# Phase memory: centring folded into the first weights, angle in turns, scans and retrieval in token halves

**Profiler page.** One profiled execution on the slowest core, in us unless ns is written; L12 is line 12 of the kernel. 1 busy time (PEld: TensorE's weight loads), 2 busy tenths in 40 slices (PEclk: granted clock), 3 DMA queues, 4 the chain that ended last, 5 costly groups with the idle time before them and its releaser, 6 DMA issues. The chain is left out here.

```text
span 556.7 us, 6487 instructions; the slowest of 8 cores (547.2 to 556.7 us)
## 1 busy us (share of the span) xinstructions
PE 474.1 (85%) x2143; PEld 281.0 (50%) x2143; DVE 331.2 (60%) x622; ACT 290.4 (52%) x478; POOL 174.9 (31%) x153
## 2 busy tenths in 40 slices
PE   4867789987999997999696999999967898767796
PEld 2446456644523323578465753433334666534586
DVE  4771559936657721587254557566116889784476
ACT  3344646542367764555345567567534655533555
POOL 1570439932000000386300000000004889470065
PEclk9679979997579998999997569999997999996999
DMA  5730034110000000270200000000036642100054
GB/s 128 205 119 0 0 78 119 33 39 0 0 1 0 2 0 1 28 196 7 91 1 1 1 1 1 0 1 0 2 87 235 152 108 81 63 1 1 1 112 70
DMA packets 13681, 27.33 MB, mean 49 GB/s; under 512 B 1824, under 2 KB 4520, under 8 KB 13520
## 3 DMA queue, kind: packets, MB, share of 16 engines
q1 hardware_dynamic: 13648, 26.91, 18.2%
HBM read 26.69 MB, written 0.22 MB: 48 GB/s over the span
## 5 line engine op out<-in xcount | busy, mean ns | idle before, releaser
L1318 DVE TENSOR_REDUCE peak<-ps 128x1 f32<-128x512 f32 (+3 forms) x152 | 96.9, 679 | 61.4 <-PE ps L1061 61.4
L528 POOL TENSOR_TENSOR hl<-hw,hh 128x512 fp32r<-128x512 f32 (+1 forms) x76 | 105.2, 1406 | 49.0 <-ACT hh L430 49.0
L1229 ACT ACTIVATE probs<-ps 128x1024 f32<-128x1024 f32 (+1 forms) x76 | 76.6, 1013 | 42.9 <-PE ps L1095 42.1
L1114 PE MATMUL ps<-probs,spread 128*32 128x512 f32 (+3 forms) x384 | 85.2, 551 | 1.4 <-issue 1.3
L264 POOL TENSOR_TENSOR w_lo<-raw_weights,w_hi 128x768 fp32r<-128x768 f32 x13 | 23.8, 1839 | 161.0 <-DVE w_hi L251 159.8
L430 ACT ACTIVATE hh<-hw 128x512 fp32r<-128x512 f32 (+1 forms) x80 | 45.7, 572 | 47.8 <-DVE hw L493 46.5
L493 DVE TENSOR_TENSOR hw<-hw,row_ring 128x512 f32<-128x512 f32 (+1 forms) x60 | 58.6, 976 | 5.2 <-DMA row_ring<-expert_rows 3.3
L1061 PE MATMUL ps<-keys,queries 32*128 32x512 f32 (+3 forms) x192 | 55.7, 474 | 3.6 <-DVE peak L1318 3.6
L481 DVE TENSOR_TENSOR hw<-sg,u_ps 128x512 f32<-128x512 f32 (+1 forms) x80 | 48.3, 607 | 10.4 <-PE u_ps L364 5.8
L410 ACT ACTIVATE sg<-g_ps 128x512 f32<-128x512 f32 (+1 forms) x80 | 42.2, 530 | 12.3 <-PE g_ps L364 11.5
L1095 PEld LDWEIGHTS ps<-queries,keys 32*128 32x128 f32 (+1 forms) x192 | 19.0, 217 | 57.3 <-issue 37.0
(11 more groups left out here) (280 smaller groups left out, 806.6 us busy)
## 6 DMA issues: line engine op xcount, KB each, us to landing
row_ring<-expert_rows SPq DMA_DIRECT2D x37, 256.0 KB, 3.9
raw_weights<-in_mlp SPq DMA_DIRECT2D x20, 384.0 KB, 8.5
row_ring<-expert_rows SPq DMA_DIRECT2D x17, 128.0 KB, 4.7
mats_levels<-in_mats_levels SPq DMA_DIRECT2D x1, 1216.0 KB, 6.3
mats_mixing<-in_mats_mixing SPq DMA_DIRECT2D x1, 832.0 KB, 4.3
mats_first<-in_mats_first SPq DMA_DIRECT2D x1, 768.0 KB, 4.6
row_ring<-expert_rows SPq DMA_DIRECT2D x3, 192.0 KB, 3.2
picked_bf<-in_picks SPq DMA_DIRECT2D x1, 512.0 KB, 11.8
```

The costliest lines, as they stand in the source:

```text
L528: pool.tensor_tensor(hl[:, slot, :], hw[:, slot, :], hh[:, slot, :].bitcast(F32), ALU.subtract).then_inc(sig("h_lo").sem, 1)
L1114: last = pe.matmul(ps[group * ROWS:(group + 1) * ROWS, CONTEXT + bank.number % 2, at:at + level.seq], values, probs[0:level.tile, step % R ...
L1229: act.activation(probs[0:tile, step % RINGS, :, 0:used], ps[0:tile, at:at + 2, 0:used], ACT.Exp, scale=SOFTMAX_SCALE).then_inc(sig("probs" ...
L1318: dve.tensor_reduce(to, of, AX.X, ALU.max).then_inc(sig("peak_found").sem, 1)
```

**Starting point.**

- time before, median of 3 runs: 562.89 us (558.45 to 569.6)
- profiled execution: its time: 558.45 us
- its span on the slowest core: 556.7 us
- first layernorm block, first to last instruction: 6.94 to 15.54 us
- phase-memory block, first matmul to last addition: 15.87 to 58.15 us
- last retrieved row group written: 36.07 us
- granted TensorE clock, 18 to 36 / 36 to 45 / 45 to 57 us: 0.69 / 0.76 / 0.88
- busy of the span: TensorE, VectorE, ScalarE, GpSimd: 85%, 60%, 52%, 31%

**Task.**

```python
# x is the layer-normed input, 4 x 512 x 128; then x_total = x_total + x + out
magnitude = sigmoid(x @ W_mag.T + b_mag) * 5.0
phi = random_phases * position * 0.01
weighted = magnitude * x
mem_r, mem_i = cumsum(weighted * cos(phi), axis=1), cumsum(weighted * sin(phi), axis=1)
inv_sqrt = 1 / sqrt(cumsum(magnitude, axis=1) + 1e-8)
phi_q = phi + x @ W_q.T + b_q
cq, sq = cos(phi_q), sin(phi_q)
retrieved_r = (mem_r * cq + mem_i * sq) * inv_sqrt
retrieved_i = (mem_i * cq - mem_r * sq) * inv_sqrt
context = concatenate([x * cos(phi), x * sin(phi), retrieved_r, retrieved_i], axis=-1)   # 512 features
h = (context - mean(context)) / sqrt(var(context) + 1e-5) * ln_g + ln_b
h = gelu(h @ W1.T + b1)                                                                  # 256
out = h @ W2.T + b2
# behind it: mixtures of experts, attention, multi-level attention, a time-mixing layer, mixtures again
```

**Change tried.** In the first block, the loads of the layer's matrices are issued (the attention's turning matrices are split off from the constants), TensorE runs six matmuls of zeros, and GpSimd sets the attention's spread buffers to zero. In the layernorm block SyncE issues the mixture's weights, GpSimd spreads the gains and makes the phase offset in turns, ScalarE makes the phase's absolute value, and TensorE takes the gain-weighted means of W1 over the features. In the memory block VectorE subtracts them, so that W1 applied to the uncentred context gives the centred product. The query angle is kept in turns, and reduced by one rounding. VectorE makes the weighted waves and does scans and retrieval in two token halves. The variance is the mean of squares minus the squared mean, summed on TensorE; the parts of mean, product and squares that come from the two waves are added before the retrieved ones. The 24 keep-warm matmuls are left out, and 10 are put ahead of the last product.

```diff
@@ -171,7 +178,10 @@
                 for c, cols in enumerate(cuts):
                     pe.wait_ge(squared.sem, squared.at(c + 1))
                     pe.matmul(var[:, c, 0:part], k.mean_of[:, :], sq[:, cols], start=True, stop=True).then_inc(variance.sem, 1)
-                k.keep_warm(pe, idle[:, :], 8 if routing else 4)
+                if "tensor" in (also or {}):
+                    also["tensor"](pe)
+                else:
+                    k.keep_warm(pe, idle[:, :], 8 if routing else 4)
                 for t in range(width // P if routing else 0):
...
@@ -187,6 +197,8 @@
                     act.activation(rs[:, cols], var[:, c, 0:part], ACT.Ln, scale=scale, bias=bias[:, 0:1]).then_inc(logs.sem, 1)
                     act.wait_ge(logs.sem, logs.at(c + 1))
                     act.activation(rs[:, cols], rs[:, cols], ACT.Exp, scale=-0.5).then_inc(rstd.sem, 1)
+                if "scalar" in (also or {}):
+                    also["scalar"](act)
                 if sigmoid_next:
                     act.preload_act_table(ACT.Sigmoid)
 
@@ -551,69 +563,84 @@
 
 TWO_PI = 2 * np.pi
 
-TURN = (6.28125, float(np.float32(0.0019350051879882812)), float(TWO_PI - 6.28125 - 0.0019350051879882812))
+TURN = (6.28125, float(np.float32(TWO_PI - 6.28125)))
...
 class PhaseMemory:
 
 
...
-    def phases(self, dve):
+        self.warm = k.ps("means_of_w1", [P, BANK], stack=stack)
+        self.means_of_w1 = self.warm[:, 0:2 * P].rearrange("p (g w) -> p g w", w=P)
+
+    def phases(self, dve, positions):
+
+        sig, phi, turns = self.k.count_of, self.phi[:, :], self.turns[:, :]
+        chain = Chain(dve, sig("dve_step"))
+        dve.wait_ge(sig("positions_in").sem, sig("positions_in").at(1))
+        chain.link(dve.tensor_scalar(phi, positions, self.vec("phases"), 0.01, ALU.mult, ALU.mult))
+        chain.link(dve.tensor_scalar(turns, phi, 1 / TWO_PI, ROUND, ALU.mult, ALU.add))
+        chain.link(dve.tensor_scalar(turns, turns, ROUND, None, ALU.subtract))
+        for part in TURN:
+            chain.link(dve.scalar_tensor_tensor(out=phi, in0=turns, scalar=-part, in1=phi, op0=ALU.mult, op1=ALU.add))
+        dve.tensor_scalar(phi, phi, ALMOST_PI, -ALMOST_PI, ALU.min, ALU.max).then_inc(sig("phase_reduced").sem, 1)
+        sig("dve_step").advance(chain.n)
+
+    def phase_sizes(self, act):
+
+        reduced = self.k.count_of("phase_reduced")
+        act.wait_ge(reduced.sem, reduced.at(1))
+        act.activation(self.size[:, :], self.phi[:, :], ACT.Abs)
+
+    def offsets(self, pool):
 
...
-
...
         for f in range(4):
-            pool.tensor_scalar(self.w1g[:, 2 * f:2 * f + 2, :], self.first_mats[:, 2 + 2 * f:4 + 2 * f, :], self.vec("ln_g", f), None, ALU.mult)
+            last = pool.tensor_scalar(self.gains[:, f, :], self.k.mean_of_4[:, :], self.vec("ln_g", f), 1.0, ALU.mult, ALU.mult)
+        last.then_inc(sig("gains_spread").sem, 1)
+        pool.wait_ge(sig("phase_reduced").sem, sig("phase_reduced").at(1))
+        pool.tensor_scalar(self.offset[:, :], self.phi[:, :], self.vec("b_q"), 1 / TWO_PI, ALU.add, ALU.mult).then_inc(sig("offset_turns").sem, 1)
+
+    def feature_means(self, pe):
+
+        sig = self.k.count_of
+        pe.wait_ge(sig("mats_in").sem, sig("mats_in").at(1))
+        pe.wait_ge(sig("gains_spread").sem, sig("gains_spread").at(1))
+        for f in range(4):
+            last = pe.matmul(self.means_of_w1[:, :, :], self.gains[:, f, :], self.first_mats[:, 2 + 2 * f:4 + 2 * f, :], start=(f == 0), stop=(f == 3))
+        last.then_inc(sig("feature_means").sem, 1)
...
+        mem_i, mem_r = (self.memory[:, n, :] for n in range(2))
+        weighted, wi, wr = (self.weighted[:, n, :] for n in range(3))
+        mean_squares, normed, hidden = self.turns, self.memory, self.waves
+        half_a, half_b = self.size, self.phi
...
             def h_ps(b, g):
-                return ps[:, 4 + b * 2 + g, 0:CH]
+                return ps[:, 4 + b, g * CH:(g + 1) * CH]
 
             with nc.Block() as block:
...
-                    k.keep_warm(pe, ps[:, 6, :], 24)
+
+                    def hidden_products(f, b):
+                        for g in range(2):
+                            last = pe.matmul(h_ps(b, g), self.w1c[:, f * 2 + g, :], context[:, f, CHUNKS[b]], start=(f == 1 and g == 0), stop=(f == 3), skip_group_check=True)
+                        return last
+
+                    pe.wait_ge(sig("weights_centred").sem, sig("weights_centred").at(1))
+                    for n, f in enumerate((1, 0)):
+                        pe.wait_ge(sig("waved").sem, sig("waved").at(n + 1))
+                        for b, cols in enumerate(CHUNKS):
+                            pe.matmul(mean_ps[b], k.mean_of_4[:, :], context[:, f, cols], start=(n == 0), stop=False)
+                        for b in range(NC):
+                            hidden_products(f, b)
+                    for n, f in enumerate((1, 0)):
+                        pe.wait_ge(sig("squared").sem, sig("squared").at(n + 1))
+                        for b, cols in enumerate(CHUNKS):
+                            pe.matmul(var_ps[b], k.mean_of_4[:, :], squares[:, f, cols], start=(n == 0), stop=False)
                     for b, cols in enumerate(CHUNKS):
...
+                        for f in (2, 3):
+                            pe.wait_ge(sig("retrieved").sem, sig("retrieved").at(b * 2 + f - 1))
+                            last = pe.matmul(mean_ps[b], k.mean_of_4[:, :], context[:, f, cols], start=False, stop=(f == 3))
                         last.then_inc(sig("context_mean").sem, 1)
...
+                        for f in (2, 3):
+                            last = hidden_products(f, b)
+                        last.then_inc(sig("hidden_product").sem, 1)
+                        for f in (2, 3):
+                            pe.wait_ge(sig("squared").sem, sig("squared").at(b * 2 + f + 1))
+                            pe.matmul(var_ps[b], k.mean_of_4[:, :], squares[:, f, cols], start=False, stop=False)
+                        pe.wait_ge(sig("mean_squared").sem, sig("mean_squared").at(b + 1))
+                        pe.matmul(var_ps[b], k.minus_mean[:, :], mean_squares[:, cols], start=False, stop=True).then_inc(sig("variance").sem, 1)
+                    k.keep_warm(pe, self.warm[:, :], 10)
                     for b, cols in enumerate(CHUNKS):
                         for g in range(2):
...
+
+                    def square(f, cols):
+                        act.activation(squares[:, f, cols], context[:, f, cols], ACT.Square).then_inc(sig("squared").sem, 1)
+
                     act.wait_ge(sig("magnitude_product").sem, sig("magnitude_product").at(1))
                     act.activation(self.rate[:, :], m_ps, ACT.Sigmoid, bias=vec("b_mag")).then_inc(sig("sigmoids").sem, 1)
                     act.activation(sin, self.phi[:, :], ACT.Sin).then_inc(sines.sem, 1)
-                    act.activation(cos, self.phi[:, :], ACT.Abs).then_inc(sines.sem, 1)
-                    act.wait_ge(sines.sem, sines.at(2))
-                    act.activation(cos, cos, ACT.Sin, scale=-1.0, bias=k.half_pi[:, 0:1]).then_inc(sines.sem, 1)
+                    act.activation(cos, self.size[:, :], ACT.Sin, scale=-1.0, bias=k.half_pi[:, 0:1]).then_inc(sines.sem, 1)
                     act.wait_ge(sig("angle_reduced").sem, sig("angle_reduced").at(1))
-                    act.activation(self.sq[:, :], angle, ACT.Sin).then_inc(sines.sem, 1)
                     act.activation(self.cq[:, :], angle, ACT.Abs).then_inc(sines.sem, 1)
-                    act.wait_ge(sines.sem, sines.at(5))
-                    act.activation(self.cq[:, :], self.cq[:, :], ACT.Sin, scale=-1.0, bias=k.half_pi[:, 0:1]).then_inc(sines.sem, 1)
+                    act.activation(self.sq[:, :], angle, ACT.Sin, scale=2 * ALMOST_PI).then_inc(sines.sem, 1)
+                    act.wait_ge(sines.sem, sines.at(3))
+                    act.activation(self.cq[:, :], self.cq[:, :], ACT.Sin, scale=-2 * ALMOST_PI, bias=k.half_pi[:, 0:1]).then_inc(sines.sem, 1)
 
                     ln_exp_table(nc, act)
                     act.wait_ge(sig("magnitude_sum").sem, sig("magnitude_sum").at(1))
-                    act.activation(self.inv[:, :], self.inv[:, :], ACT.Ln, scale=MAGNITUDE, bias=k.tiny[:, 0:1]).then_inc(sig("logs").sem, 1)
-                    act.wait_ge(sig("logs").sem, sig("logs").at(1))
-                    act.activation(self.inv[:, :], self.inv[:, :], ACT.Exp, scale=-0.5, bias=k.log_magnitude[:, 0:1]).then_inc(sig("rstd").sem, 1)
                     for b, cols in enumerate(CHUNKS):
-                        for f in range(4):
-                            act.wait_ge(sig("context_centred").sem, sig("context_centred").at(b * 4 + f + 1))
-                            act.activation(squares[:, f, cols], context[:, f, cols], ACT.Square).then_inc(sig("squared").sem, 1)
```

(149 more changed lines are left out.)

103 lines of the change are left out of this document (16 added, 87 removed).

**Estimate beforehand.** Only a chain of short dependent steps with engine joins, in the first 58.15 us, was taken to count. Gains of 0.5 to 1 us (opening), 1.5 (retrieval) and 11 (tail) sum to 13: 562.9 - 13 = 550 us, range 544 to 557.

**After the run.** New time over old: 0.977, so faster.

The change makes the kernel faster: the ratio of the times is 0.977, 95% interval 0.970 to 0.985, about 12.9 us of the 565.66 us (565.66 x 0.0228) that the kernel before took on this chip. The median over all 12 runs is 558.82 us (545.25 to 566.91) against 565.66 us (556.68 to 573.12).

The account below looks back on a forecast made before the run.

Parts of the forecast that it names:

- the tail: Memory stage after the last retrieved row: 22.1 us before, 10.5 to 11.5 us afterwards, a gain of 11 us.
- the opening: Stretch before the memory stage: scaled weights go, spread memsets and twelve weight issues move in; gain 0.5 to 1 us.
- retrieval: Memory stage up to the last retrieved row: 20.2 us before, 18.5 to 19 us afterwards, gain 1.5 us.
- mean 5.23 us at the low clock: Part of the 22.1 us behind retrieval in the kernel before: six mean calls on TensorE, taking 5.23 us.
- Nine calls, 4.1 us, follow the last retrieved half: TensorE behind retrieval: only nine calls remain, 0.45 us each in two passes of 0.23, 4.1 us.
- What follows the calls: End of the memory stage: logarithm, exponential and table load 2.4 us, GELUs 1.7, output and addition 1.4, latencies 0.8.
- GpSimd's fills beside VectorE: In retrieval, GpSimd's products move to VectorE as half-width operations, with the fills now beside them; no separate size given.
- The step: The forecast for the opening: layernorm starts near 8.4 us instead of 6.97, and 8.4 + 6.5 gives 15.
- twelve issues: Weight issues now inside layernorm, 0.54 us each: 6.5 us from 8.4, giving 15.
- The way to slower: Without keep-warm matmuls, 34 TensorE calls at 0.87 us, issues hold layernorm 2 us; stage ends near 60, time 565; chance 0.03.

**Why the prediction was right, and where it missed.**

The prediction gave 550 us from 562.9, a gain of 13 us made in the tail of the memory stage. The measured ratio is 0.977 (0.970 to 0.985), a gain of 12.9 us; on 562.9 us it gives 550.1, inside the range of 544 to 557. The interval leaves the gain anywhere from 8.6 to 17.1 us, so an agreement to 0.1 us is chance. The stage ends 13.5 us earlier at the median of the cores (57.69 to 44.18). Its account of the tail was right. Of its three terms the opening had the wrong sign (a loss of 0.5 us for a gain of 0.5 to 1), and the two others were short by about 1 us each (retrieval 2.5 us for 1.5, tail 12.1 for 11). That these errors cancelled is luck.

- **Main cause: half of TensorE's products left the tail.** Once the centring is folded into W1, the product of a feature group needs no mean, so mean, W1 products and squares of the two wave groups run while VectorE still retrieves. With these products put back behind each half's retrieval, at a held clock, the stage ended at 51.91 us and not 44.18, 7.7 us later, and the tail was 17.13 us and not 9.81: 7.3 of the 12.1 us by which it had shrunk from 21.89. With the centring itself back on VectorE the stage ended at 53.11, 8.9 us later. The folding alone is thus worth the 1.2 us between the two, and at most 2.9, as the run with the centring back still took the waves' means early (four calls, 1.7 us). Part of that is the order of this run, which centred both halves only behind the whole retrieval; a run with the folding alone was not made. The folding's worth lies in what it lets start early.
- **The clock** stands in the prediction only as "mean 5.23 us at the low clock", without a price of its own. The kernel before ran the six mean calls behind its retrieval cold (5.23 us), and on seven cores the last product too (3.15 to 3.68 us against 1.99). On core 2, where the mean calls took 4.3 us and the last product ran at the full clock, the tail was 19.45 us against the median of 21.89. So some 2.4 us of the 12.1 are the clock, by a comparison of cores and not by a run. The kernel after ran both at the full clock.
- **"Nine calls, 4.1 us, follow the last retrieved half": held.** They start at 34.60 and end at 38.65 on core 6. The 0.45 us for each call took the full clock for granted, and it was there. The prediction's tail of 10.5 to 11.5 us (its terms add up to 10.4) was too long: it measured 9.8. What follows the calls was put at 6.3 us, and is 44.00 - 38.65 = 5.35.
- **The token halves** were not given a price of their own. With retrieval in one piece the stage ended 2.65 us later: the halves cost VectorE 0.8 us (18.31 against 17.54) and take 3.2 us off the tail, which overlaps with the 7.7 us above and is not added to them.
- **Retrieval, 18.5 to 19 us forecast from the stage's first matmul: 18.31 measured**, from 20.78; the forecast started from one core's 20.2. The prediction counted on GpSimd's fills beside VectorE to cost something, and they did. GpSimd's conversion of the picks lasted from 27.56 to 29.52, and the VectorE subtraction beside it took 2.10 us where its like takes 0.41. The Trainium skill, SBUF — State Buffer, "Who interferes with whom", says that a VectorE instruction with two SBUF inputs contends with a GpSimd instruction that reads SBUF, and not with one that only writes it. The trace agrees on both: with the spread memsets beside the retrieval, the same VectorE operations stayed at 0.41 us.
- **Opening, gain of 0.5 to 1 us: missed.** The stage starts 0.5 us later (15.63 to 16.12). The step said that twelve issues would take 6.5 us from 8.4 and end near 15; they took 7.1 from 8.61 and ended at 15.69, and the stage's first matmul came 0.44 us behind the last, which the step left out. And it compared with one core's start of 15.87, where the median was 15.63. With the issues moved out of the layernorm block, only two cores started earlier, at 14.42: on the other six layernorm's first products ran at half clock (2.04 against 1.10 us), and ScalarE's table load, ending at 15.59, held the join as long. With the spread memsets moved out of the first block, layernorm started at 7.96 where it was 8.65; the six warm-up matmuls end at 7.66 there and probably hold it, which no run tried.
- **The way to slower** was that without its 24 warm-up matmuls TensorE runs all 34 calls at the low clock. It did not happen: on core 6 the granted clock was 0.60 from 22 to 26 us, and 1.00 from 26 on, while the wave products kept the engine busy. The Trainium skill, TensorE: Matmul & The Clock Gate, "Part 1: The HAM clock gate", names two levels of the clock, 1.2 and 2.4 GHz; a call of mean or W1 is two instructions of 0.43 or of 0.22 us here, which is that ratio. In the kernel with the centring back on VectorE, leaving all warm-up matmuls out cost 0.4 us.
- **What bounds the stage now** the prediction did not say. From the first wave product (22.34 on core 6) to the last variance call (38.65) TensorE has no gap. When the retrieval became 1.7 us shorter, with the issues moved, the stage ended at 44.03 against 44.18; only the two cores that had also started 1.7 us earlier ended earlier, by 1.1 and 1.4 us. So the end follows the first wave, which GpSimd makes behind the angle, and the cold first calls of TensorE: 2.04 + 3.62 us on core 1, which ends at 45.11, and 2.05 + 2.39 us on core 6, which ends at 44.00.

**What to carry to other kernels.**

When a normalization follows a wide product, look at which of its groups are ready before the last one: folding the centring into the weights pays little by itself (1.2 to 2.9 us here), and much by what can then run early (7.7 us). Work moved into an opening stage is not free because the engine idles there: what ends last in a joined stage may be an issue queue or a table load, and when one is removed the next stands close behind (the issues ended at 15.69, the table load then at 15.59). Before shortening the engine that seems to feed a stage, see whether the one behind it has a gap at all; 1.7 us of retrieval were worth nothing at the end.

**What the runs showed that was not expected.**

- The same layernorm products, started at 8.65 us on all eight cores and 1.0 us behind the same warm-up matmuls, took 1.10 us on three cores and 2.04 us on five. Whether a short warm-up has brought the clock up differs from core to core.
- After 2.83 to 2.84 us of idle time the last product of the kernel before took 3.15 to 3.68 us on seven cores and 1.99 us on one. After the same 2.83 us that of the kernel with the centring on VectorE and no warm-up matmuls took 1.99 us on six cores and 2.76 and 2.81 us on two. Idle time alone did not tell the clock here; why they differ was not tried.
- A GpSimd conversion of 128x2048 elements (1.96 us) held a two-input VectorE operation for its whole length, 2.10 us in place of 0.41, while 3.8 us of GpSimd memsets of 128x2176 elements each slowed none. It went the other way too: with these memsets back in the memory block, the 128x128 conversion behind them ran beside a row of two-input VectorE operations, and on seven of the eight cores it was the conversion that took 3.25 us in place of 0.45, while they kept their 0.41.
